# Input in one transfer, and two pairs of projection weights from joined arrays

## The edit

The input is issued as one transfer, with 4 KB for each partition, and all four tiles wait for it. Wq and Wk come from one array in which each partition has the row of Wq and behind it that of Wk (4 KB), by one transfer on one semaphore; Wqp and Wkp likewise. The joining is done on the host. The order of the loads is then Wq with Wk, Wqp with Wkp, Wv, lambda, Wo; before it was Wqp, Wv, Wq, Wk, lambda, Wkp, Wo. The feed-forward weights (`f`) are still issued by GpSimd.

```diff
+X_PARTS = 1
-LOADS = "w2 w4 f2 w0 w1 l0 f1 w3 w5 f0"
+LOADS = "p0 p2 w4 f2 l0 f1 w5 f0"

+        def paired(n):
+            return f"p{n - n % 2}" in LOADS.split()

 # SyncE
-            for n in range(2):
-                sp.dma_start(x_in[:, 2 * n:2 * n + 2], x_rows[:, 2 * n:2 * n + 2]).then_inc(x_loaded[n], 16)
+            for n in range(X_PARTS):
+                tiles = slice(NT // X_PARTS * n, NT // X_PARTS * (n + 1))
+                sp.dma_start(x_in[:, tiles], x_rows[:, tiles]).then_inc(x_loaded[n], 16)
             for token in LOADS.split():
                 what, n = token[0], int(token[1:])
-                if what == "w":
-                    sp.dma_start(raw[n] if n < 5 else w_o[:], (wq, wk, wqp, wkp, wv, wo)[n]).then_inc(w_loaded[n], 16)
+                if what == "p":
+                    sp.dma_start(flat[:, n * C * D:(n + 2) * C * D], (wqk, wqkp)[n // 2].rearrange("p n c d -> p (n c d)")).then_inc(w_loaded[n], 16)
+                elif what == "w":
+                    source = (wqk, wqkp)[n // 2][:, n % 2] if n < 4 else (wv, wo)[n - 4]
+                    sp.dma_start(raw[n] if n < 5 else w_o[:], source).then_inc(w_loaded[n], 16)

 # ScalarE, step W
-                    act.wait_ge(w_loaded[n], 16)
+                    act.wait_ge(w_loaded[n - n % 2 if paired(n) else n], 16)

 # VectorE, step LN
-                        dve.wait_ge(x_loaded[t // 2], 16)
+                        dve.wait_ge(x_loaded[t * X_PARTS // NT], 16)
                         dve.bn_stats(stats[:, t], x_in[:, t]).then_inc(ln_stats, 1)
```

More of the change, by code:

```diff
@@ L77, with phase_attention_and_ffn @@
 PV_PARTS = [((0,), 2), ((1, 3), 4), ((2,), 5)]
-def phase_attention_and_ffn(nc, x, wq, wk, wqp, wkp, wv, wo, lam_raw, w_gate, w_up, w_down, out):
+def phase_attention_and_ffn(nc, x, wqk, wqkp, wv, wo, lam_raw, w_gate, w_up, w_down, out):
     S, D = x.shape
@@ L1025, in by_half @@
         return rows(_np.asarray(w).reshape(d, 2, heads // 4, 2, d // heads).transpose(0, 1, 3, 4, 2).reshape(d, d))
-    same = {n: by_half(inputs[f"L0_attn_{n}"]) for n in ("Wq", "Wk", "Wqp", "Wkp")}
+    same = {n: _np.stack([by_half(inputs[f"L0_attn_{w}"]) for w in pair], axis=1) for n, pair in (("Wqk", ("Wq", "Wk")), ("Wqkp", ("Wqp", "Wkp")))}
     same["Wv"] = rows(_np.asarray(inputs["L0_attn_Wv"]))
```

## The computation

```python
xn = layernorm(x)                                  # 512 x 256, no gain or bias
q, k, v = split(xn @ Wq), split(xn @ Wk), split(xn @ Wv)
amp(t) = softplus(t) / sqrt(mean(softplus(t)**2, -1) + 1e-6)
phi_q, phi_k = pi*tanh(split(xn @ Wqp)), pi*tanh(split(xn @ Wkp))
phase = (amp(q)cos(phi_q)) @ (amp(k)cos(phi_k)).T + (amp(q)sin(phi_q)) @ (amp(k)sin(phi_k)).T
scores = (q @ k.T + 0.5*tanh(lambda)[head] * phase) / 4
attn = softmax(causal(scores)) @ v @ Wo
ffn = (silu(xn @ w_gate.T/127) * (xn @ w_up.T/127)) @ w_down.T/127
out = x + attn + ffn
```

## Where the time went without the edit

| | us |
|---|---|
| median of 3 runs (lowest, highest) | 94.03 (93.65, 94.36) |
| profiled execution, its own time | 94.63 |
| its span, slowest core (core 4) | 92.7 |
| spans of the 8 cores | 91.1 to 92.7 |
| TensorE busy | 84.6 (91%) |
| VectorE busy | 63.7 (69%) |
| ScalarE busy | 58.2 (63%) |
| GpSimd busy | 35.8 (39%) |

### One profiled run, no edit

The page is one execution under the profiler, slowest core; times in us unless marked ns, Lnnn a source line. Parts: engine busy times, 40 slices in busy tenths (PEclk is TensorE's granted clock), DMA queues, the critical chain, the costliest instruction groups (busy, mean ns, idle before and its releaser), DMA issues.

```text
span 92.7 us, 2425 instructions; the slowest of 8 cores (91.1 to 92.7 us)
## 1 busy us (share of the span) xinstructions
PE 84.6 (91%) x973; PEld 49.9 (54%) x973; DVE 63.7 (69%) x106; ACT 58.2 (63%) x83; POOL 35.8 (39%) x40
## 2 busy tenths in 40 slices
PE   5995999899999999999999999999999999999800
PEld 3782654584435534453445464574569446399700
DVE  2759889919999999997999866697675006290600
ACT  5010999990889999789669977991794447500000
POOL 6894000075898006999490896620000000000000
PEclk9999999999999999999999999999999999999999
DMA  1886999965005000338300046150000000000221
GB/s 49 234 233 207 220 178 155 197 230 181 0 0 203 23 7 2 113 121 300 140 12 7 28 143 243 63 212 0 7 0 2 7 0 0 0 7 7 107 67 60
DMA packets 5653, 8.73 MB, mean 94 GB/s; under 512 B 760, under 2 KB 2568, under 8 KB 5640
## 3 DMA queue, kind: packets, MB, share of 16 engines
q1 hardware_dynamic: 5208, 7.36, 23.9%
q0 software_dynamic: 432, 1.18, 8.1%
HBM read 4.46 MB, written 0.52 MB: 54 GB/s over the span
## 4 chain that ended last, share of the span: by engine, by line
PE 53%; ACT 20%; POOL 6%; issue 6%; DVE 4%; DMA 4%; SPq 0%; ACTq 0%; POOLq 0%; DVEq 0%
PE ps_m L975 14%; PE ps_ot L993 10%; PE ps_w L812 6%; PE ps_w L868 5%; PE ps_w L820 5%; DMA x_in<-in_x 4%; PE ps_w L916 3%; PE ps_m L834 2%; PE ps_w L932 2%; ACT feat_c L527 2%; POOL amp_work L298 2%; ACT feat_t L517 2%; ACT amp_work L466 2%; PE ps_m L932 2%; ACT cs_part L478 2%
## 5 line engine op out<-in xcount | busy, mean ns | idle before, releaser
L558 ACT ACTIVATE probs<-ps_m 128x1024 f32<-128x1024 f32 x20 | 19.7, 1021 | 8.2 <-PE ps_m L834 7.9
L682 DVE TENSOR_REDUCE row_max<-ps_m 128x2 f32<-128x1024 f32 (+2 forms) x14 | 12.3, 908 | 0.2 <-PE ps_m L834 0.2
L975 PE MATMUL ps_m<-stacks 64*128 64x512 f16 (+3 forms) x128 | 12.1, 298 | 0.1
L845 PE MATMUL ps_ot<-still 128*128 128x256 bf16 x68 | 10.0, 302 | 1.1 <-POOL still L384 1.1
L682 DVE TENSOR_REDUCE row_max<-ps_w 128x2 f32<-128x768 f32 (+2 forms) x10 | 7.6, 794 | 4.3 <-PE ps_w L834 4.3
L993 PE MATMUL ps_ot<-probs,v_all 128*32 128x512 f32 (+3 forms) x128 | 10.1, 438 | 0.0
L812 PE MATMUL ps_w<-x_hi,w_f 128*128 128x512 f16 x32 | 8.9, 380 | 0.1
L845 PEld LDWEIGHTS ps_ot<-still 128*128 128x128 bf16 x68 | 7.0, 108 | 3.0 <-POOL still L384 1.1
L701 DVE STREAM_TRANSPOSE w_f<-ps_ot 128x512 f32<-128x512 f32 x4 | 2.8, 709 | 8.3 <-PE ps_ot L993 8.3
L975 PE MATMUL ps_m<-strips 64*128 64x512 f16 (+3 forms) x64 | 7.6, 296 | 0.0
L975 PEld LDWEIGHTS ps_m<-stacks 64*128 64x128 f16 x128 | 4.6, 94 | 3.1 <-issue 1.4
(11 more groups left out here) (138 smaller groups left out, 190.4 us busy)
## 6 DMA issues: line engine op xcount, KB each, us to landing
stacks<-cs_part SPq DMA_DIRECT2D x8, 256.0 KB, 2.5
stacks<-dot_part SPq DMA_DIRECT2D x4, 256.0 KB, 3.0
stacks<-cs_part SPq DMA_DIRECT2D x8, 128.0 KB, 2.1
x_in<-in_x SPq DMA_DIRECT2D x2, 256.0 KB, 3.3
strips<-dot_part SPq DMA_DIRECT2D x4, 128.0 KB, 2.7
w_gu<-in_w_gate POOLq DMA_DIRECT2D x1, 384.0 KB, 11.3
w_d<-in_w_down POOLq DMA_DIRECT2D x1, 384.0 KB, 12.4
w_gu<-in_w_up POOLq DMA_DIRECT2D x1, 384.0 KB, 14.9
```

What stands on the lines that cost most here:

```text
L558: act.activation(probs[:, q, f], m_banks(s), ACT.Exp, scale=SCORE).then_inc(exp_done, 1)
L682: ins = dve.tensor_reduce(row_max[:, j, q, qt, f % 2::2], m_banks(s)[:, :, c0:c1], AX_X, ALU.max)
L845: pe.matmul(ps_o[:, half * S // 2:(half + 1) * S // 2], still[:, 0:P], still[:], start=True, stop=True)
L975: pe.matmul(banks[:, bank, col:col + width], v[:, KEY, kt * P:(kt + 1) * P], v[:, QRY, kt * P:S], start=(half == 0 and n < 2), stop=False)
```

## Expected

The prediction took the input's arrival to bound the kernel at the start, where the change acts. 94.03 + 0.75 - 0.4 - 0.1 gave 94.3 us, with 94.2 us put as likeliest and a range of 93.3 to 95.0 us.

## Measured

New time over old: 1.0039, so close to no change.

| | before | after |
|---|---|---|
| median us (lowest, highest) | 94.05 (93.65, 94.36), 19 runs | 94.36 (94.05, 95.33), 19 runs |
| ratio, 95% interval | | 1.0039 (1.0024, 1.0055) |
| profiled execution: own time, span | 94.63, 92.7 | 94.29, 92.4 |
| spans of the 8 cores | 91.1 to 92.7 | 91.3 to 92.4 |

The kernel became 0.4% slower, about 0.3 to 0.4 us.

What follows compares the result with a forecast made beforehand.

Steps and rivals of the forecast that it cites:

- smoother traffic behind the input: After the input's transfer: calmer traffic takes a little off the 0.3 us lost; likeliest time 94.2 instead of 94.3 us.
- Statistics after the landing: VectorE at the start: all four statistics come after the input's landing, 1.5 us instead of 0.75, so 0.75 us added.
- The earlier landing: Input transfer: whole input at about 4.5 us, by 0.4 us for the issue and 0.1 us for larger rows.
- The 0.4 us between the issues: Input transfer: the second half no longer waits for its own issue, worth 0.4 us.
- The 0.1 us for larger rows: Input transfer: 128 rows of 4 KB may move somewhat faster than 256 of 2 KB, an estimated 0.1 us.
- The delay passed on in full: From statistics to kernel time: statistics done at 6.0 us instead of 5.7 us, counted as 0.3 us lost.
- Weights too early to matter: First projections: Wq and Wk landing earlier gains nothing; Wv, perhaps 2 us later, is expected still in time.
- The way to a slower kernel: Joined Wq and Wk hold the input's landing at 5.3 us: 1.1 us lost, 95.1 us; slower by over 1%: 0.18.

## Review

### Why the prediction came out right, and which terms did not

**The main cause.** The loss of 0.4% comes from the input's single transfer: VectorE can no longer take the statistics of the first two tiles while the second half is under way. With the input alone joined the kernel was 0.6% slower (ratio 1.0058, 1.0009 to 1.0108); with the weights alone joined it was as before (0.9987, 0.9949 to 1.0025). The spans of the cores in these executions say the same: the mean of the eight was 91.64 us before (13 executions), 91.98 us with the input alone joined (8) and 91.68 us with the weights alone joined (4), the slowest core's 92.23, 92.81 and 92.22 us. The prediction had this mechanism, and its time, 94.2 us, lies 0.16 us below the measured 94.36 us. That closeness is in part luck: it gave back too much for an earlier landing and passed on too much of the delay, and the two cancelled. The little that it took off for smoother traffic behind the input shows in no run.

**Statistics after the landing, 0.75 us added: nearly as said.** Four in one stretch took 1.40 to 1.41 us on every core, and began when the input was there. Two took 0.75 us, so 0.66 us was added.

**The earlier landing, 0.5 us given back: mis-sized.** The prediction took 0.4 us for the issue no longer waited for and 0.1 us for rows of 4 KB, and expected the input at 4.5 us. Over the eight cores the single transfer landed at 4.54 to 5.43 us, mean 4.98; the second half landed before at about 5.09 us on the mean (the start of the second pair of statistics). So about 0.1 us was given back, and the statistics ended 0.54 us later, not 0.3. The 0.4 us between the issues was not worth 0.4 us. A likely reason, not tested apart, is that two transfers that follow each other on busy DMA engines end when their bytes are through: on core 4 the engines' busy share from 2.5 to 4.5 us was 0.76 or more before and 0.93 or more after, in steps of 0.5 us. The 0.1 us for larger rows was worked out from no row, and fewer and larger rows did not make the bytes cheaper: 4776 packets instead of 5208, at a DMA share of 24.0% instead of 23.9%. The core that the rows were taken from, core 4, was an early one in both traces (4.97 us for the second half before, 4.60 us for the whole after); the landings of eight cores differ by 0.9 us. The Trainium skill (DMA: Bandwidth & Descriptors, section Bandwidth) advises batching DMAs to 1 MiB or more for 75% of peak. No row here is that large; what this case shows is that 512 KB in one piece came no more than 0.1 us sooner than the second of two pieces of 256 KB, and that the first piece, which is what the next engine could have begun with, was there 1.3 us sooner on core 4 (statistics started at 3.70 us and waited again until 4.97 us).

**The delay passed on in full: wrong.** The prediction took 0.3 us at the statistics for 0.3 us of time. On the cores with an early input nothing was passed on, because something else ended last there, which the prediction did not see: VectorE's first normalised tile and GpSimd's fill of `strips`, 6.2 to 8.06 us, did not run at the same time. On core 4 before, the tile started at 7.19 us and took 1.04 us, ending 0.15 us behind the fill; with the fill held back until the tiles were written it took 0.41 us. So only a core whose tiles start later than about 7.8 us (8.23 less 0.41) is delayed, and from there on fully. That was one core before (first projection at 11.20 us) and four after; of these one, at 7.88 us, lost 0.1 us, and three had their first projection at 11.25 to 11.38 us and the spans of 92.2 to 92.4 us that were the longest of the profiled execution. Before, the longest span, 92.7 us, belonged to a core that started on time and was held by its last writes of the output, up to 4.1 us each. That too keeps a delay at the start from reaching the time in full. So 0.54 us at the statistics became 0.14 us at the mean first projection. The Trainium skill (SBUF — State Buffer, section SBUF: two separate sides) says that VectorE, in an instruction of a two-port mode, and GpSimd use a shared pair of SBUF ports under an exclusive lock, and that the one that comes second is blocked for the whole of the other's instruction. The trace agrees with a hold until the fill's end: on seven cores the tile took 0.66 to 1.28 us and ended 0.14 to 0.16 us behind the fill, 0.41 us without the fill. That it is these ports that hold it, and that this tile ran in such a mode, no run here shows; and as it ended sooner than its own 0.41 us behind the fill, some of its time did lie beside the fill.

**Weights too early to matter: right.** On the slowest cores Wq landed at 8.8 us before and the joined pair at about 7.7 us, and over all cores of both kernels ScalarE took it at 10.1 to 10.7 us without a wait. Wv, which the prediction put some 2 us later, came at 10.2 instead of 7.8 us, and nobody waited for it either. It is no law of the kernel: with the fill held back, two cores had Wq as their last wait, 0.7 us on one.

**The way to a slower kernel, the joined weights holding the input until 5.3 us: such landings came, but not by that cause.** With the input in halves and the joined weights behind it the last statistics ended at 5.31 to 5.92 us on four cores, earlier than before. Landings as late as 5.79 us came without joined weights too, in the kernel with the input alone joined. Traffic of the own core's weights, joined or not, seems to cost the input something: held back until the input was there, they left it landing at 4.63 us on the mean instead of 4.95 us, in one execution each.

**Open.** Why the input of some cores lands up to 1.5 us later than that of others in the same execution was not tried. Whether the fill in another place makes the kernel faster stays open too: held back, the ratio to before was 0.9971 with an interval from 0.9919 to 1.0024.

### What to carry to other kernels

A load that is cut in two lets the next engine work on the first part while the second is under way; joining it adds that work behind the landing, here 0.66 us, and gives back only what the transfer really ends earlier, here 0.1 us. Before a delay at the head of a chain is taken for a delay at its end, look for an instruction that takes much longer than its equals (1.04 us beside 0.4 us): it may be held by something else, and then swallows the delay up to that thing's end. Where the slowest core sets the time, read the stage on every core, not only on the one that the page shows, and see whether that core was late in this stage at all.

### What the runs showed of the hardware that was not expected

A fill of 128 x 2048 words by GpSimd held VectorE's `TENSOR_SCALAR` on f32 in SBUF until 0.15 us behind its end, on every core where the tile began well inside the fill (0.66 to 1.28 us instead of 0.41 us before the change), while `BATCH_NORM_STATS2` (0.41 us each) and the small operations between (0.15 to 0.16 us each) ran beside the fill at their usual length.

The clock fell where weights came late. With the weights held back until the input was there, the windows of the slowest core (core 7) show the granted clock, the column before the DMA share, falling once TensorE had been left waiting for weights:

```profile
0.00:8.00 8.00, 6.89 (x40) 5.19 (x41) 4.01 (x15) 1.69 (x3) 6.78 (x17) 1.00 0.33 83
8.00:12.00 4.00, 2.76 (x22) 1.88 (x20) 2.52 (x6) 1.19 (x2) 0.06 (x1) 1.00 1.02 198
12.00:16.00 4.00, 2.33 (x6) 0.73 (x6) 0.69 (x1) 0.63 (x1) 0.00 (x0) 0.65 0.95 198
16.00:20.00 4.00, 1.62 (x7) 0.58 (x7) 1.29 (x2) 1.15 (x2) 0.00 (x0) 0.92 1.01 226
20.00:24.00 4.00, 2.44 (x10) 0.89 (x7) 1.90 (x2) 2.93 (x6) 0.00 (x0) 0.50 0.09 31
24.00:30.00 6.00, 6.00 (x78) 3.44 (x77) 3.89 (x6) 4.96 (x8) 1.17 (x2) 0.76 0.37 134
30.00:90.00 60.00, 59.58 (x759) 31.56 (x760) 45.52 (x69) 45.44 (x63) 27.81 (x22) 1.00 0.19 68
```

The first column after the window is its length, then come the busy times of TensorE, its weight load, VectorE, ScalarE and GpSimd. From 20 to 24 us the clock was 0.50 of full, the lower of its two levels, and from 24 to 30 us TensorE was busy throughout at a mean of 0.76. What that cost can't be told from this run: ScalarE's three waits for weights on this core come to 9.0 us (2.7, 4.0 and 2.3), and its span, 101.5 us, is 9.1 us longer than the 92.4 us of the same core in the changed kernel. Core 5, where ScalarE waited for weights only once, 1.6 us for Wv, kept a mean clock of 1.000 and a span of 93.0 us; core 7 had a mean of 0.950.
